# The last mixture of experts: experts, way back, combination and store in one block

### What is the reference?

```python
def _L3_ffn_ref(inputs, gate_w, gate_b, w1, b1, w2, b2):
    B, S, D, F, E, K = (2, 256, 256, 1024, 8, 2)
    x = inputs.reshape(-1, inputs.shape[-1])
    n = x.shape[0]
    gate_probs = jax.nn.softmax(x @ gate_w + gate_b, axis=-1)
    weights, selected = jax.lax.top_k(gate_probs, K)
    weights = weights / jnp.sum(weights, axis=-1, keepdims=True)
    comb = jnp.zeros((n, E), x.dtype).at[jnp.arange(n)[:, None], selected].set(weights)
    h = jax.nn.gelu(jnp.einsum('nd,edf->enf', x, w1) + b1[:, None, :])
    expert_out = jnp.einsum('enf,efd->end', h, w2) + b2[:, None, :]
    out = jnp.einsum('ne,end->nd', comb, expert_out)
    return out.reshape(inputs.shape[:-1] + (out.shape[-1],))
...
x = x + _L3_ffn_ref(_layernorm(x, axis=-1), L3_ffn_gate_w, ...)
```

### What does the change do?

The bias of the second product is no longer added through the router: `f3_b2` is loaded, repeated on all partitions, 1 MB behind the second weights, and VectorE adds the expert's row of it when it takes a result tile out of PSUM. The transposition of the router's weights goes, with its buffers. The first four gathers are issued by GpSimd inside the sort. Gathered rows and results have rings of four, so the loops of the engines have bodies of four tiles. The block of `combine` goes: its loads, its weighted sums and its stores stand at the end of the experts' block, behind a semaphore that GpSimd raises once its scatters have landed; the loads are 256 KB each, twice as many as before, and land where the second weights were. This block ends without the drain of GpSimd. The semaphores of layer six are retired, so that the next attention clears them.

```diff
-            router = lambda tmp: Router(c, tmp, "f3", by_tokens(PL), renorm=True, bias=small[:, KC * EW:KC * EW + E],
-                                        transposed=True, into=(comb, combT))
-            token_at, result_at, _, expert_of, weight = dispatch(c, ctx, "f3", router, loads=load)
+                sp.dma_start(B2[:], d["f3_b2"]).then_inc(w_loaded, 16)
+
+            router = lambda tmp: Router(c, tmp, "f3", by_tokens(PL), renorm=True, bias=small[:, KC * EW:KC * EW + E])
+            token_at, result_at, _, expert_of, weight = dispatch(c, ctx, "f3", router, loads=load, first_rows=first_rows)
...
+        XG, B2 = sb("rows_in", [P, RING, D]), sb("bias_down", [P, E, D])
+        gathered, y_stored = c.f3_gathered, c.f3_stored
+
+        def gather(token_at, g):
+            nc.gpsimd.indirect_dma_start(XG[:, g % RING, :], None, XN, bass.IndirectOffsetOnAxis(
+                ap=token_at[:, g:g + 1], axis=0)).then_inc(gathered[g % RING], 16)
+
+        def first_rows(token_at):
+            for g in range(RING):
+                gather(token_at, g)
...
-            with nc.Block() as block:
+            with nc.Block(no_gpsimd_drain=True) as block:
                 @block.gpsimd
                 def _(pool):
-                    credit(pool, x_read, 2)
-                    credit(pool, y_free, 2)
-                    move_rows(nc, pool, 4, XN, XG, gathered, x_read, token_at, YB, YS, y_stored, y_free, y_copied,
-                              result_at)
+                    credit(pool, y_free, RING)
+                    lag = RING + 2
+                    landed = lambda t: pool.wait_ge(y_stored[t % RING], 16 * (t // RING + 1))
+                    for g in range(RING, NG + lag):
+                        if g < NG:
+                            pool.wait_ge(x_read, g - RING + 1)
+                            gather(token_at, g)
+                        t = g - lag
+                        if t >= 0:
+                            if t >= 2:
+                                landed(t - 2)
+                                pool.sem_inc(y_free, 1)
+                            pool.wait_ge(y_copied, 2 + t + 1)
+                            nc.gpsimd.indirect_dma_start(YS, bass.IndirectOffsetOnAxis(ap=result_at[:, t:t + 1], axis=0),
+                                                         YB[:, t % RING, :], None).then_inc(y_stored[t % RING], 16)
+                    landed(NG - 2)
+                    landed(NG - 1)
+                    pool.sem_inc(results_stored, 1)
+
+                @block.sync
+                def _(sp):
+                    sp.wait_ge(results_stored, 1)
+                    for b in range(NB):
+                        for ch in range(CHOICES):
+                            r = (ch * NT + 2 * b) * P
+                            sp.dma_start(YG[:, b, ch], YS[r:r + 2 * P].rearrange("(t p) d -> p t d", p=P)
+                                         ).then_inc(back[b], 16)
+                    for b in range(NB):
+                        sp.wait_ge(used, 2 * CHOICES * (b + 1))
+                        sp.dma_start(out[b].rearrange("(t p) d -> p t d", p=P), c.X[:, 2 * b:2 * b + 2, :]
+                                     ).then_inc(stored, 16)
+                    sp.wait_ge(stored, 16 * NB)
...
-                    piped_tiles(pe, first, step, 2)
+                    piped_tiles(pe, first, step, 2, RING)
...
-                    def copy_y(g, i, p):
+                    def add_bias(g, q):
+                        e = which(dve, g)
                         dve.wait_ge(y_free, g + 1)
                         dve.wait_ge(down_done, g + 1)
-                        nc.vector.tensor_copy(YB[:, p, :], PY[:, p, 0:D]).then_inc(y_copied, 1)
+                        nc.vector.tensor_tensor(YB[:, q, :], PY[:, q % 2, 0:D],
+                                                B2[:, ds(e, 1), :].rearrange("p a d -> p (a d)"), ALU.add
+                                                ).then_inc(y_copied, 1)
...
-                    piped_tiles(dve, first, step, 2)
-
-        combine(c, "f3", YS, weight, bias=(combT, small[0:4 * E, KC * EW + E:]), out=out)
+                    piped_tiles(dve, first, step, 2, RING)
+
+                    for b in range(NB):
+                        dve.wait_ge(back[b], 16 * CHOICES)
+                        for ch in range(CHOICES):
+                            for i in range(2):
+                                t = 2 * b + i
+                                if ch:
+                                    dve.wait_ge(used, 4 * b + 1 + i)
+                                nc.vector.scalar_tensor_tensor(
+                                    c.X[:, t, :], YG[:, b, ch, i, :], weight[:, ch * NT + t:ch * NT + t + 1],
+                                    c.X[:, t, :], ALU.mult, ALU.add).then_inc(used, 1)
...
             lora_ffn(c, d)
+            retire(c)
```

More of the change, by code:

```diff
@@ L1638, with __init__ @@
 class Router:
-    def __init__(self, c, ctx, name, PL, renorm, bias=None, transposed=False, into=None):
+    def __init__(self, c, ctx, name, PL, renorm, bias=None, into=None):
         nc = c.nc
         sb = lambda n, s: ctx.enter_context(nc.sbuf_tensor(f"{name}_{n}", s, F32))
-        self.c, self.PL, self.renorm, self.bias, self.transposed = c, PL, renorm, bias, transposed
-        self.comb = into[0] if into else sb("comb", [P, NT, 4 * E])
-        self.combT = into[1] if into else sb("combT", [4 * E, NT * P]) if transposed else None
+        self.c, self.PL, self.renorm, self.bias = c, PL, renorm, bias
+        self.comb = into if into is not None else sb("comb", [P, NT, 4 * E])
         self.S3 = [P, NT, E]
@@ L1655, in __init__ @@
         self.ct_filled, self.ct_copied = c.sem(f"{name}_ct_filled"), c.sem(f"{name}_ct_copied")
-        if transposed:
-            self.PT = ctx.enter_context(nc.psum_tensor(f"{name}_pcomb", [P, 2, 512], F32))
         self.done = 0
@@ L1722, in exponential @@
         self.c.nc.scalar.activation(self.Pr[:], self.Pr[:], ACT.Exp).then_inc(self.exped, 1)
[L1724 to L1756, removed]
 RING = 4
@@ L2142, in work @@
         self.router = Router(self.c, ctx, "f2", self.logits[:].rearrange("p (q i) e -> p q i e", q=NBLK),
-                             renorm=False, into=(self.comb, None))
+                             renorm=False, into=self.comb)
         self.CT, self.LOW = sb("comb_t", [P, TB]), sb("low", [P, 2, 2, TB])
@@ L2585, in _ @@
                     beside.act(act, 1)
-                if router.transposed:
-                    router.turn_act(act)
             @block.tensor
@@ L2610, in _ @@
                     beside.pe(pe, 2)
-                if router.transposed:
-                    router.turn_pe(pe)
             @block.vector
@@ L2689, in dispatch @@
     return token_at, result_at, place_of, expert_of, weight
[L2692 to L2711, removed]
 def piped_tiles(eng, first, step, ahead, ring=2):
@@ L2816, in moe_gelu_ffn @@
         YS = nc.dram_tensor("f3_results", ((CHOICES * NT + NG) * P, D), F32, kind="Internal").ap()
-        combT = sb("comb_t", [4 * E, NT * P])
-        comb = sb("comb4", [P, NT, 4 * E])
+        XG, B2 = sb("rows_in", [P, RING, D]), sb("bias_down", [P, E, D])
[6 more added lines that the diff above has]
+                gather(token_at, g)
         with nc.psum_tensor("f3_logits", [P, TPB, NBLK, EW], F32) as PL:
@@ L2833, in moe_gelu_ffn @@
             ps = lambda n, s: m.enter_context(nc.psum_tensor(f"f3_{n}", s, F32))
-            XG, XGT, WS = mb("rows_in", [P, 2, D]), mb("rows_t", [P, 2, D]), mb("w_static", [P, 2, GELU_STATIC])
-            HS, YB = mb("hidden", [P, 2, n_ch * P]), mb("rows_out", [P, 2, D])
+            XGT, WS = mb("rows_t", [P, 2, D]), mb("w_static", [P, 2, GELU_STATIC])
+            HS, YB = mb("hidden", [P, 2, n_ch * P]), mb("rows_out", [P, RING, D])
+            YG = W2[:, :, 0:CHOICES * 2 * D].rearrange("p b (c t d) -> p b c t d", c=CHOICES, t=2)
@@ L2836, in moe_gelu_ffn @@
             PX, PH, PY = ps("rows_p", [P, 2, 512]), ps("up", [P, 2, n_ch * P]), ps("down", [P, 2, 512])
-            gathered, y_stored = [sem("gathered0"), sem("gathered1")], [sem("y_stored0"), sem("y_stored1")]
-            y_free = sem("y_free")
+            y_free, results_stored = sem("y_free"), sem("results_stored")
+            back, used, stored = [sem(f"back{b}") for b in range(NB)], sem("back_used"), sem("out_stored")
             x_read, xt_copied, w_copied = sem("x_read"), sem("rows_t_copied"), sem("w_copied")
@@ L2840, in moe_gelu_ffn @@
             up_ready, h_done, down_done, y_copied = sem("up_ready"), sem("h_done"), sem("down_done"), sem("y_copied")
+            all_loaded = 16 * (2 * E + 1)
             which = lambda eng, g: eng.value_load(expert_of[0:1, ds(g, 1)], min_val=0, max_val=E - 1)
-            with nc.Block() as block:
+            with nc.Block(no_gpsimd_drain=True) as block:
                 @block.gpsimd
                 def _(pool):
-                    credit(pool, x_read, 2)
```

(54 more changed lines are left out.)

### Where does the old version spend its time?

The page is one execution under the profiler, slowest core; times in us unless marked ns, Lnnn a source line. Parts: engine busy times, 40 slices in busy tenths (PEclk is TensorE's granted clock), DMA queues, the critical chain, the costliest instruction groups (busy, mean ns, idle before and its releaser), DMA issues. The chain is left out here.

```text
span 1831.5 us, 27255 instructions
## 1 busy us (share of the span) xinstructions
PE 1639.4 (90%) x9970; PEld 1214.6 (66%) x9971; DVE 958.5 (52%) x1685; ACT 563.0 (31%) x1156; POOL 612.2 (33%) x464
## 2 busy tenths in 40 slices
PE   8899789799999999789988879999978739999995
PEld 5466567667888777557746644555546519999993
DVE  1599768746666655552366933323438762222224
ACT  3332244331111111323324544222115513333330
POOL 0045424205444444137722403333303212333320
PEclk9899889899999999989998999999979869999996
DMA  6100000130000000413330020000050050111114
GB/s 202 48 18 27 9 1 0 55 130 1 1 1 1 1 1 1 156 46 100 96 117 1 1 89 1 1 1 0 1 202 1 24 215 32 37 34 37 36 30 146
DMA packets 35960, 87.12 MB, mean 48 GB/s; under 512 B 5152, under 2 KB 22176, under 8 KB 33312
## 3 DMA queue, kind: packets, MB, share of 16 engines
q1 hardware_dynamic: 28384, 65.45, 10.1%
q0 software_dynamic: 7488, 20.46, 3.6%
HBM read 69.37 MB, written 16.52 MB: 47 GB/s over the span
## 5 line engine op out<-in xcount | busy, mean ns | idle before, releaser
L703 PE MATMUL a_staging<-a_xT,a_M 128*128 128x256 f32 x768 | 172.9, 386 | 8.2 <-DVE a_V L847 7.4
L703 PEld LDWEIGHTS a_staging<-a_xT,a_M 128*128 128x128 f32 x768 | 143.5, 193 | 36.3 <-DVE a_V L847 10.3
L896 POOL TENSOR_TENSOR a_rotated<-a_U,a_V 128x512 f32<-128x512 f32 x96 | 122.4, 1277 | 118.9 <-DVE a_V L847 118.9
L2869 PEld LDWEIGHTS f_up<-f_rows_t,f_w_static 128*128 128x128 f32 x1248 | 148.0, 195 | 1.9
L2869 PE MATMUL f_up<-f_rows_t,f_w_static 128*128 128x128 f32 x1248 | 148.1, 278 | 0.0
L2913 ACT ACTIVATE f_hidden<-f_up,f_w_static 128x128 f32<-128x128 f32 x312 | 88.9, 368 | 178.2 <-PE f_up L2869 178.2
L2880 PE MATMUL f_down<-f_w,f_hidden 128*128 x624 | 141.0, 379 | 0.0
L2880 PEld LDWEIGHTS f_down<-f_w,f_hidden 128*128 128x128 f32 x624 | 115.6, 190 | 14.1
L2941 DVE COPY f_rows_out<-f_down 128x256 f32<-128x256 f32 x39 | 16.6, 424 | 191.0 <-PE f_down L2880 191.0
L1215 POOL TENSOR_TENSOR a_S<-a_S,a_rc 128x1024 f32<-128x1024 f32 x32 | 60.2, 1902 | 156.0 <-DVE a_rc L1172 156.0
L2709 POOL DMA_INDIRECT f_results<-f_rows_out,f_result_at x39 | 63.1, 1619 | 125.7 <-DVE f_rows_out L2941 125.7
(11 more groups left out here) (382 smaller groups left out, 3620.5 us busy)
## 6 DMA issues: line engine op xcount, KB each, us to landing
f_w<-in_f_w SPq DMA_DIRECT2D x8, 1028.0 KB, 14.8
f_rows_back<-f_results SPq DMA_DIRECT2D x16, 512.0 KB, 8.3
f_w<-in_f_w SPq DMA_DIRECT2D x8, 1024.0 KB, 11.7
a_raw<-in_a_raw SPq DMA_DIRECT2D x8, 768.0 KB, 4.4
a_raw<-in_a_raw SPq DMA_DIRECT2D x8, 576.0 KB, 4.3
f_rows<-f_xn SPq DMA_DIRECT2D x8, 512.0 KB, 2.8
f_raw<-in_f_w SPq DMA_DIRECT2D x8, 384.0 KB, 3.2
f_w_expert<-in_f_we SPq DMA_DIRECT2D x1, 2816.0 KB, 10.4
```

The costliest lines, as they stand in the source:

```text
L703: ins = nc.tensor.matmul(self.STG[:, i % 2, ab * SQ:(ab + 1) * SQ], self.M[:, k, ab, ch * P:(ch + 1) * P], xT[:, b % 2, k, :], start=(k == ...
L896: nc.gpsimd.tensor_tensor(QR[:, ch], U[:, u], V[:, u], ALU.add).then_inc(r_done, 1)
L2869: ins = nc.tensor.matmul(PH[:, p, ch * P:(ch + 1) * P], WS[:, p, k * GELU_F + ch * P:k * GELU_F + (ch + 1) * P], XGT[:, p, k * P:(k + 1) * ...
```

### What were the times without the change?

| what | us |
|---|---|
| median of 3 runs (1830.7 to 1833.73) | 1833.72 |
| profiled execution, its own time | 1833.28 |
| its span, first to last instruction | 1831.5 |
| from 1507.7 to 1795.0 (experts): stretch | 287.3 |
| TensorE busy in it, granted clock 0.99 | 286.11 |
| from 1795.0 to 1805.0: TensorE busy | 0.00 |
| from 1805.0 to 1831.5 (way back, combination, store): VectorE busy | 18.24 |
| combination: distance between two pairs of tiles | 2.30 |
| loads of W2, 8 MB in all, end of the DMA traffic | 1493 |

### Faster or slower?

Change in run time: -1.0%.

The kernel after takes 1810.36 us (median of 5 runs, 1808.66 to 1816.66) against 1832.77 us (5 runs) for the kernel before. The ratio is 0.9895, with a 95% interval from 0.9877 to 0.9914: about 19 us faster, between 16 and 23. (The two medians alone lie 22.4 us apart; the runs of the kernel before spread from 1825.53 to 1833.73.) The profiled execution took 1815.78 us with a span of 1814.0, 17.5 us less than the span before.

What follows compares the result with a forecast made beforehand. TensorE was taken to fill the experts' stretch, so only its two ends could move: 1833.7 - 12.7 - 3.3, about 1817.5 us, between 1811 and 1825; faster 0.93, same 0.03, slower 0.04.

Steps and rivals of the forecast that it cites:

- 12.7 at the end: From last scatter to end of the combination: shorter gap, earlier first sum and cheaper sums together save 12 to 13 us.
- 3.3 at the start: Between token list and first turn of rows: gathers issued in the sort bring that turn near 1504.5, saving about 3 us.
- the first load: Way back, first load to VectorE's first sum: 6.1 us with 1 MB, about 4.5 us expected with half of that.
- the sums: VectorE's weighted sums, eight pairs of tiles: 5 us saved without the bias, of which the loads may take back some.
- the size (6.8 us, measured 6.78): Last scatter to first load: without a block's end between, as in the second layer's experts, the gap shrinks by about 6.8 us.
- The bias: VectorE's combination: each pair of tiles costs 1.67 us in place of 2.30 with the bias; eight pairs save 5 us.
- What was said to move nothing: Experts' stretch, TensorE busy 286 of 287 us: deeper rings, wider loop body and bias on VectorE leave it as is.
- The prediction's way to a slower kernel: Experts' four-tile loop: code waits of 2 to 3 us in nine passes end near 1840 us; slower given 0.04.

### Why was the prediction right, and where its sizes were off?

The change was forecast to gain about 16 us: from 1833.7 to 1817.5, with a range from 1811 to 1825 (its own terms, 12.7 at the end and 3.3 at the start, add up to 1817.7). The ratio of 0.9895 makes the gain about 19 us, and the two traces, from the writing of the token list (the rows that the sort hands to the gathers) to the end, 17.7. On the forecast's base the ratio gives 1814.5 us, inside the range; the median of the kernel after by itself, 1810.36, lies 0.6 us under it. Direction and places were right.

In part the sum came out by luck. From the start of the last scatter to the end of the span the kernel after is 12.0 us shorter (35.7 to 23.7), and 12 to 13 were forecast; but the first load gave 1.1 us more than its term, the sums about 1 us less than was left for them, and the end of the stores took back 0.7 that no term had.

**The main cause.** The largest single part of the gain is the drain of GpSimd at the end of the experts' block. From the start of the last scatter to the first load of the way back the kernel before needs 9.25 us, the kernel after 2.47. With nothing changed in the kernel before but the keyword that leaves this drain out, the distance is 2.81 us and the kernel 0.9965 of its time, 6.4 us faster. The prediction had the size (6.8 us, measured 6.78), taken from another layer of the same kernel that loads its results back inside one block, so that nothing of a block's end lies between. But it gave the end of a block as the cause and did not know of the drain in it, and without the drain the boundary of two blocks costs little: the kernel after, cut into two blocks again without a drain, needs 2.92 us and is no slower. Nor does the drain cost anything where nothing waits for it: put back at the end of the single block, it left the time at 0.9905 of that before (0.9880 to 0.9930) and the end of the span 3.28 us behind the last sum. What is left, 2.47 us, is mostly the scatter itself: the last two land 2.4 us after their issue (median). The Trainium skill, "DMA: Bandwidth & Descriptors", section "Anatomy of one DMA — SWDGE (gpsimd) path", gives 2.0 us plus the bytes over 436,000 per us; for a tile of 128 KB that is an estimate of 2.3 us, and the 2.4 measured for the last two agrees. The scatters among the experts took longer, 3.0 us at the median, and the gathers there 2.7 to 2.8.

**The bias.** The prediction took 0.63 us off each of eight steps of the combination, 5 us in all, and let the loads take back some. Both halves held. With nothing but the bias left out of the kernel before, the sums, from the start of the first to the end of the last, take 12.75 us in place of 17.80. In the kernel after they take 14.55, for the most part since two waits for loads, 1.30 and 0.24 us, stand among them; the variants of the kernel after, with the same sums, took 13.0 to 13.4. The bias costs nothing where it went: VectorE adds it to each result tile while TensorE is busy, in 0.42 us per tile, as long as the copy that it replaces.

**The first load.** From the first load to the first sum, with half the bytes, 4.5 us were forecast; it took 3.38, against 6.09 before. The gain of this term was sized too small by 1.1 us. The stores had no term: they took 5.5 us from issue to landing in place of 2.5, and 3.30 us went by from the last sum to the end, against 2.57.

**The start.** This is the term that was most mis-sized: 3.3 us were forecast, by the first turn of rows (the transposition of the first gathered tile), which in fact comes 4.1 us sooner after the token list (7.42 to 3.32); up to the first product of the up projection it is 4.8 (9.76 to 4.99). The prediction gave all of it to the gathers, and left out that the transposition of the router's weights, at the end of the sort, also held the block open: in the kernel before ScalarE copied its last part until 1503.1 us, with the tokens known at 1500.5. With the gathers of the kernel after put back in the experts' block, and the transposition still gone, the first up product comes 7.87 us behind the token list. So 2.9 us belong to the gathers, and the other 1.9, by the traces, to the transposition; no run left that out by itself.

There is more in the 2.9 us than the earlier start. The first two gathers of the kernel after take 1.01 and 0.96 us on GpSimd and run mostly ahead of VectorE's copies of the first weights, which begin at 1502.92. In the kernel before the first two run for a good part beside these copies and take 1.58 and 1.55 us, and so does the third of the kernel after, with 2.00. That the copies are the reason is not shown.

**What was said to move nothing, moved nothing.** Between 1532 and 1760 us TensorE is busy without a gap in both kernels. With rings and loop bodies of two in the kernel after, the experts took the same 284.80 us as with four. The prediction's way to a slower kernel, waits for code in a loop of four tiles, did not come about.

The 0.9 us by which the experts' stretch is shorter in the trace after (285.74 to 284.80) are no gain of the change. Of the eight kernels traced four take 284.5 to 284.8 us there and four 285.6 to 285.7, and kernels with the same code fall on both sides: without the drain the kernel before takes 284.47. The difference lies in the first tile. Its 64 products of the up projection take 8.7 to 8.9 us in the four short stretches and 9.7 to 10.0 in the four long ones. TensorE starts them at a granted clock of 0.50 (1.2 GHz) everywhere; between 3.5 and 4.9 us behind the first product the clock is 1.00 (2.4 GHz) in the four short ones and still 0.50 in the four long ones. TensorE's timeline and the view by windows of the kernel before, a long one, and then the same of the kernel after, a short one:

```profile
1510.05 9.96 PE L2869 MATMUL f_up<-f_rows_t,f_w_static 128*128 128x128 f32 x64
1513.55:1514.95 1.40, 1.40 (x8) 1.40 (x8) 0.00 (x0) 1.14 (x4) 0.00 (x0) 0.50 0.00 0
...
1505.50 8.91 PE L2789 MATMUL f_up<-f_rows_t,f_w_static 128*128 128x128 f32 x64
1509.00:1510.40 1.40, 1.40 (x15) 1.40 (x14) 0.00 (x0) 1.14 (x4) 0.33 (x1) 1.00 0.36 114
```

Eight products fit into the one stretch and fifteen into the other.

How far the smaller loads helped by themselves was not tried, nor why the sums met waits in the profiled execution of the kernel after and hardly in its variants.

### What carries over to other kernels?

Where all engines stand still for several microseconds at the end of a block, with GpSimd's last transfer long landed, try the block's end without the drain first: here that was one keyword, and worth nearly as much as the merging of two blocks (6.4 of 6.8 us). In both kernels GpSimd itself waits for the semaphores of its scatters before it leaves the block, so the order of the data does not rest on the drain. A block lasts until its slowest engine leaves it, so look for work of no hurry at its end, such as a transposition needed only much later, as well as for work that could start in it. A term taken from the same pattern elsewhere in the same trace (1.5 us from the issue of a scatter to the loads) proved right in size here although the reason given for it was not: what the borrowed pattern leaves out, here the whole end of a block, should be taken apart before it is named as the cause.

### What had not been expected of the hardware

The drain of GpSimd at the end of the experts' block costs 6.4 us (9.25 us from the last scatter to the first load with it, 2.81 without) though the last scatter has landed: in the kernel before it lands about 2.4 us after 1795.8, and the first load comes at 1805.0. No engine shows busy time in those 6.8 us. What the drain waits for is not shown by these traces.
